# An unread 128x384 TensorE product ahead of the wait for the token's error, in the test-time-training stage of a vision tower

**Trace summary.** How to read it: one execution, slowest core, us unless ns; L and a number is a source line. 1 busy time by engine, 2 the same in 40 slices (tenths; PEclk the granted TensorE clock), 3 DMA queues, 4 the chain that set the end, 5 groups by cost and what they waited for, 6 DMA issues and landing times. The chain is left out here.

```text
span 12432.1 us, 250572 instructions
## 1 busy us (share of the span) xinstructions
PE 11043.1 (89%) x85552; PEld 6751.7 (54%) x85552; DVE 6272.9 (50%) x17573; ACT 3884.4 (31%) x7109; POOL 3225.3 (26%) x5969
## 2 busy tenths in 40 slices
PE   7999999878888888588878878878886999999999
PEld 5666666545555555355555555555553444444444
DVE  7888888666666666423232233232232444444444
ACT  4555555445555555211111111111111222222222
POOL 5655665444555555200000001000000000000000
PEclk9999999989999999677767778776777999999999
DMA  0000000000000000000000000000000000000000
GB/s 8 12 12 12 12 12 12 15 10 16 15 14 16 15 15 15 11 2 2 2 2 2 2 2 2 2 2 2 2 2 8 9 8 9 8 8 9 8 9 8
DMA packets 324837, 104.15 MB, mean 8 GB/s; under 512 B 301143, under 2 KB 324379, under 8 KB 324379
## 3 DMA queue, kind: packets, MB, share of 16 engines
q1 hardware_dynamic: 323708, 96.32, 3.3%
q10 hardware_dynamic: 672, 0.80, 0.0%
HBM read 57.60 MB, written 65.14 MB: 10 GB/s over the span
## 5 line engine op out<-in xcount | busy, mean ns | idle before, releaser
L642 POOL TENSOR_SCALAR k_rows<-kt,head_mask 64x196 f32<-64x196 f32 x3840 | 1700.6, 461 | 1289.3 <-ACT kt L520 1254.3
L1686 PE MATMUL e_bank<-e_xt,e_w 128*128 128x512 f32 x3136 | 1603.3, 641 | 0.0
L567 DVE TENSOR_REDUCE row_max<-bank 128x8 f32<-128x392 f32 x1024 | 576.3, 563 | 973.8 <-PE bank L446 962.2
L530 ACT COPY probs_t<-bank 128x512 f32<-128x512 f32 x1024 | 600.5, 586 | 1409.8 <-PE bank L457 1385.8
L446 PE MATMUL bank<-k_rows,q_rows 128*64 128x392 f32 x3840 | 1001.4, 548 | 5.0 <-POOL k_rows L642 4.6
L1686 PEld LDWEIGHTS e_bank<-e_xt,e_w 128*128 128x128 f32 x3136 | 558.8, 196 | 788.6 <-issue 786.4
L1734 DVE TENSOR_SCALAR e_hid<-e_bank 128x512 f32<-128x512 f32 x784 | 538.3, 690 | 780.2 <-PE e_bank L1686 762.2
L470 PE MATMUL bank<-v_blk,probs_t 128*64 128x18 f32 x16384 | 923.6, 214 | 1.7 <-DVE oa L593 1.7
L470 PEld LDWEIGHTS bank<-v_blk,probs_t 128*64 128x64 f32 x16384 | 821.6, 137 | 168.7 <-issue 160.1
L1705 PE MATMUL e_bank<-e_hid,e_w 128*64 128x512 f32 x3136 | 871.0, 634 | 0.0
L1732 ACT ACTIVATE e_hid<-e_bank 128x512 f32<-128x512 f32 x784 | 468.2, 597 | 1275.5 <-PE e_bank L1686 1275.5
(11 more groups left out here) (361 smaller groups left out, 18503.6 us busy)
## 6 DMA issues: line engine op xcount, KB each, us to landing
first<-xo SPq DMA_DIRECT2D x256, 49.0 KB
xa<-shifted_in SPq DMA_DIRECT2D x256, 49.0 KB
second<-xo SPq DMA_DIRECT2D x256, 49.0 KB
e_xg<-x_tokens SPq DMA_DIRECT2D x98, 128.0 KB, 2.2
out<-e_res SPq DMA_DIRECT2D x98, 128.0 KB, 2.0
x_tokens<-second SPq DMA_DIRECT2D x112, 85.8 KB
shifted_in<-first SPq DMA_DIRECT2D x112, 36.8 KB
shifted_in<-first SPq DMA_DIRECT2D x16, 224.0 KB
```

The source lines that it names most:

```text
L530: nc.scalar.copy(probs_t[:, p % 2, :, :].rearrange("p a b -> p (a b)"), ps_pt[p % 2][:, :]).then_inc(pt_ready, 1)
L567: nc.vector.tensor_reduce(row_max[:, p % 2, :], s, AX.X, ALU.max).then_inc(max_ready, 1)
L642: i = nc.gpsimd.tensor_scalar(rows_of(group)[0:C, u, windows, h, :], src_k, head_mask[:, h:h + 1], 1.0, ALU.mult, ALU.mult)
L1686: nc.tensor.matmul(ps_h[n % 4][:, :], w1[:, e, half * P:(half + 1) * P], xt[:, u, :], start=True, stop=True).then_inc(h_psum, 1)
```

**Starting point.**

| what | value |
|---|---|
| median time of 3 runs | 12368.74 us (12239.68 to 12396.24) |
| the profiled execution: its own time, span of its trace | 12433.77 us, 12432.1 us |
| busy share of the span: PE, PEld, DVE, ACT, POOL | 89%, 54%, 50%, 31%, 26% |
| mean granted clock of TensorE over the span | 0.881 |
| granted clock from 5300 to 9300 us, where the fast weights run | 0.76 |

**Reference program.**

```python
def _mlp(params, z):
    W0, W1, P0, P1 = params
    h = z @ W0 + z @ P0
    h = jax.nn.silu(h)
    return h @ W1 + h @ P1

def loss_fn(params, kk, vv):
    pred = _mlp(params, kk)
    return jnp.mean((pred - vv) ** 2)

def step(carry, xs):
    cp, cm = carry
    k_t, v_t, q_t, a_t, th_t, e_t = xs
    g = jax.vmap(jax.grad(loss_fn))(cp, k_t, v_t)
    s = lambda c: c[:, :, None]
    nm = jax.tree_util.tree_map(lambda m, gg: m * s(e_t) - s(th_t) * gg, cm, g)
    np_ = jax.tree_util.tree_map(lambda p, m: p * (1.0 - s(a_t)) + m, cp, nm)
    out_t = jax.vmap(_mlp, in_axes=(0, 0))(np_, q_t)
    return (np_, nm), out_t
```

**Patch.** Between the last product of the prediction and the wait for `dp`, TensorE now makes one more product in each token: the 128x128 identity as weights, 384 columns of the state `s0_t` as data, into the first 384 columns of `ps_da`. Nobody reads the result: the backward products start `ps_da` anew.

```diff
             def _(pe):
                 mm = nc.tensor.matmul
 
+                def keep_busy(bank, n):
+
+                    mm(bank[:, 0:n], ident[:, :], s0_t[:, 0:2, :].rearrange("p b f -> p (b f)")[:, 0:n], start=True, stop=True)
+
                 def main(out, pad, state, order, more=False):
...
                         last = mm(ps_pred[4 * L * j:4 * L * j + 4 * L, 0:2 * C], window(a_pad[:, half], b), s1[:, half, b, :],
                                   start=(half == 0 and r == 0), stop=(half == 1 and r == QUAD - 1))
                     last.then_inc(pred_psum, 1)
+                    keep_busy(ps_da, 384)
                     need(pe, dp_ready, q + 1)
                     for part in range(2):
                         last = mm(ps_dp[C * part:C * part + C, 0:B], dp[:, :], columns(diag[:, part, :], n), start=True, stop=True)
```

**After the run.** New time over old: 0.960, so faster.

| | before | with the change |
|---|---|---|
| median time | 12382.49 us (12239.68 to 12471.85) | 11840.05 us (11825.56 to 11859.30) |
| the profiled execution, span | 12432.1 us | 11823.9 us |
| mean granted clock over the span | 0.881 | 0.937 |

The ratio of the times is 0.960, with a 95% interval of 0.952 to 0.968: the change makes the kernel faster by 4%, 542 us from median to median. The ratios in this document go by fast executions alone, which leaves out those more than 1.5% above the fastest of the same kernel, so a ratio can differ from the quotient of the two medians. The spread between executions shrinks too, from 232 us to 34 us.

What follows compares the result with a forecast made beforehand. TensorE sets the pace in the fast weights, busy 3390 of 4000 us at a mean clock of 0.76. Recovering 2.6 us in 224 tokens, 580 us, less 60, gives about 520 us: 11,850 us expected, between 11,670 and 12,220.

Steps and rivals of the forecast that it cites:

- 520 us of gain: Over 224 tokens of the fast weights: 580 us of clock cost recovered, less 60 us, gives back about 520 us.
- the low clock costs the mean token about 2.6 us: Fast weights: the average token pays about 0.6 of the 4.22 us excess at the low clock, 2.6 us.
- the product about fits in the wait and adds at most 0.1 us at the high level: TensorE's 0.90 us wait for the error: 384 columns take about 1.0 us at the high level, partly overlapping neighbours.
- it delays a token at the low level by 0.4 to 0.9 us: At the wait for the error, the product takes about 1.8 us at the low level, delaying the token 0.4 to 0.9.
- The 60 us taken off: Allowance of 60 us for the clock falling in gaps between groups and coming back late, and the product's own time.
- the remaining short waits might still drop the clock, for 12,480 us: Strongest opposing way: other short waits still drop the clock; the product adds 0.5 us to each of 224 tokens, 110 us.
- the product works by filling the gap: The clock falls just after TensorE's 0.90 us wait for the error; filling that gap was to bring all gain.

**Why the prediction held, and which of its reasons did not.**

The kernel with the product took 11840 us where 11850 was forecast, within the forecast range of 11,670 to 12,220. The sum held in the main: 520 us of gain were forecast, 542 lie between the medians and 608 between the two profiled executions, of which the one before was 51 us above its median. What the prediction took to bring the gain, that the product closes a gap, was not borne out.

**The main cause.** With 384 columns of unread product ahead of the wait for the token's error, the clock no longer falls within a token (127 falls in 196 tokens before, none now). TensorE's granted clock in the fast weights is 0.93 instead of 0.76, and the mean token within a group takes 9.50 us instead of 12.24. That is 535.7 of the 608.2 us between the two profiled executions; another 65.0 come from the stretches between groups. No work was saved: a token that ran at 2.4 GHz throughout took 9.41 us before and takes 9.41 us now. What is gone is the part of the tokens that ran at 1.2 GHz.

**That the low clock costs the mean token about 2.6 us.** Held, a little low: the mean token had 2.83 us above the shortest (12.24 against 9.41). The forecast took this from the mean clock of 0.76 over the fast weights as a whole; within the 196 tokens it was 0.72. The trace of the kernel before shows how it came about, in busy time and granted clock by stretch:

```profile
7068.00:7071.00 3.00, 2.94 (x57) 2.13 (x46) 0.89 (x4) 0.00 (x0) 0.00 (x0) 0.87 0.00 0
7071.00:7072.00 1.00, 0.16 (x5) 0.19 (x6) 0.96 (x4) 0.00 (x0) 0.00 (x0) 1.00 0.00 0
7072.00:7082.00 10.00, 9.71 (x80) 6.18 (x82) 2.12 (x11) 0.97 (x4) 0.00 (x0) 0.51 0.01 2
7082.00:7085.00 3.00, 2.59 (x50) 1.80 (x42) 1.24 (x5) 0.00 (x0) 0.00 (x0) 0.93 0.00 0
```

In the stretch from 7071 to 7072 us TensorE is busy for 0.16 us only, as it waits for the error, at full clock; the next ten microseconds run at 0.51, though it is busy for 9.71 of them; then the clock is up again, in time for the next wait. This token is no exception: 126 of the 127 falls within tokens began less than 1 us after the first product that reads the error had started, as the prediction had read it from the timeline.

**That the product about fits in the wait and adds at most 0.1 us at the high level.** Held, with 0.00: from the last product of the prediction to the first use of the error it is 1.33 us with and without it. Placed behind the wait, the same product costs 0.81 us per token.

**That it delays a token at the low level by 0.4 to 0.9 us.** This hardly came to pass: 183 of 196 tokens now take less than 9.6 us, so few are left that run at the low level while they wait. The 60 us taken off for the product's own time and the falls between groups were too much; the excess that remains within groups is 0.09 us per token, some 18 us over the 196. Between groups the clock still falls, to 0.59 over 8 us where TensorE had been idle for 3.09, but less often than before (29 times instead of 47), and these intervals became 65.0 us shorter.

**That the remaining short waits might still drop the clock, for 12,480 us.** This way to the other side did not come about. The waits for `dp_pad` and `dh` are still there in the tokens of the kernel with the change, in which the clock never falls:

```profile
7103.01 1.07 PE L1096 MATMUL f_bank<-f_s_t,f_dp_pad 128*32 128x256 f32 x16 [0.29 <-ACT f_dp_pad L1297]
...
7106.64 0.62 PE L1134 MATMUL f_bank<-f_gk,f_dh 128*128 128x16 f32 x4 [0.25 <-DVE f_dh L1432]
```

**That the product works by filling the gap.** This step failed, for the idle time need not be filled. With the product behind the wait, which then was as open as before (0.90 us idle per token), the clock was 0.92 and the excess, the mean token's time above the shortest, 0.28 us; the clock fell 8 times within tokens. And filling is not enough: three products of 16 columns left 0.12 us of idle time, and the clock was 0.85, with 76 falls. Nor is it the other length of the token: with no product, and VectorE made 0.79 us slower instead, the token at the high level was as long (10.20 us) as with the product behind the wait (10.23), but the clock was 0.79, with 126 falls, and the time 12422 us, a ratio of 1.003 to the kernel before. What the good runs have in common is a product of 128 to 384 columns, or two of 384, directly ahead of the wait or directly behind it. Being somewhere in the token was worth less: at its end, the same 384 columns left a clock of 0.86, 64 falls and 12139 us.

So the position ahead of the wait does two things that the prediction had as one: beside the wait, the work holds the clock; ahead of the wait, it does so at no cost in time. Between the two places lie 224 us (12064 against 11840), of which the product's own 0.81 us in each of 224 tokens make 181.

The Trainium skill says in "TensorE: Matmul & The Clock Gate", section "What's actually happening", that the low clock is TensorE's resting state and that activity lifts it. This case's runs agree: product work lifted the clock from 0.76 to 0.92 with the idle time left as it was, and more idle time without work left it at 0.79. The same page, section "A second HAM failure mode: psum-queue depth-cycling", tells of a kernel in which short, frequent idle times between groups of matmuls made the clock swing between its two levels. The kernel before agrees, with 0.90 us of idle time in a token of 13.64 us. The run with the product behind the wait has the same idle time and hardly swings, so by these runs the idle time alone does not decide it.

**What stays open.** Why the three short products and the product at the token's end bring about half of the way, and why the mere delay took the excess from 2.83 to 2.22 us, was not taken apart. The traces show only what happened to the falls: with the three short products and with the product at the token's end the clock fell 76 and 64 times within tokens instead of 127, with the delay as often as before (126 times), but for less time (1089 us of the 196 tokens at 1.2 GHz against 1337). What it is about a product that keeps the clock up, its width, its columns in all or its nearness to the wait, was not separated either: the three short ones have 48 columns together, an eighth of 384.

**What to carry to other kernels.**

Where TensorE is busy for most of a stage and its granted clock is still far below 1.00, compare the length of the same loop step at the two levels: here 13.64 against 9.42 us, which put a price on the clock before anything was changed. An unread, wide product next to the step's longest wait bought most of that back here; put it ahead of the wait, in the time that the engine would sit idle anyway, and no wider than that time holds, as a second one cost 53 us. What width is needed elsewhere no run here shows, so try a few. Judge it by the granted clock and by the length of the shortest step, not by how little idle time is left.

**What the runs showed of the hardware that was not expected.**

- One wait of 0.90 us in a token was followed by some 10 us at 1.2 GHz, in which TensorE was busy for 9.71 of 10 us: the time at the low level was ten times the wait, and the token took 13.64 us instead of 9.42.
- 128 columns were enough for most of it: they took the excess, the mean token's time above the shortest, from 2.83 to 0.55 us with 0.46 us still idle; 256 took it to 0.24, 384 to 0.09.
- A wait made 0.79 us longer in each of 224 tokens cost next to nothing in the whole (ratio 1.003, interval 0.9995 to 1.0066), since the excess fell by 0.61 us at the same time: the clock fell as often as before, but stayed down for less time.
